# Four-layer graph network: the fourth layer's attention prepares each group one group sooner, and three matmuls a group go

## The diff under test

Each step that prepares a group runs one group sooner: while VectorE adds group g, it reads the edge values of group g + 4 (before: g + 3) and takes the maxima of g + 3 (before: g + 2); ScalarE copies the weights of g + 2 and exponentiates g + 3; TensorE transposes the weights of g + 2 ahead of the sums of g + 1, and the logits of g + 4 behind them. `corr` and `rsum` get four buffers instead of two. The three unread matmuls a group, and the waits in front of them, are gone. The ring of gathered rows keeps its five groups.

```diff
--- before.py
+++ after.py
@@ -239,8 +239,8 @@
         lane_no = sb("lane_no", [P, 1])
         att = sb("att", [P, 5, G])
         runmax = sb("runmax", [P, 2, 1 + G])
-        corr = sb("corr", [P, 2, G])
-        rsum = sb("rsum", [P, 2, G])
+        corr = sb("corr", [P, RG, G])
+        rsum = sb("rsum", [P, RG, G])
         ev = sb("ev", [P, G])
         bias = sb("bias", [P, 2, G])
         mv = sb("mv", [P, KC, 8])
@@ -289,7 +289,7 @@
         one_hot = cslot[0:T, 0:SLOTS]
         one_hot_3 = cslot[0:T, :]
         cols = att[:, :, :].rearrange("p i g -> p (i g)")
-        bins = corr[:, :, :].rearrange("p i g -> p (i g)")
+        bins = corr[:, 0:2, :].rearrange("p i g -> p (i g)")
         end_at = ends[:, 0, 2, :].bitcast(I32)
         Xf = X[:, :, :].rearrange("p t d -> p (t d)")
         job_xT = [None, z1[:, 0:2 * D], bc[:, 0:2, :].rearrange("p v d -> p (v d)")]
@@ -916,17 +916,19 @@
                 act.wait_ge(sem["mask_part"], g * G + G)
                 act.sem_inc(sem["mask_logit"], 1)
 
-            def exponentials(g, q):
+            def exponentials(g, r):
+
+                q = r % 2
 
 
                 wait(act, sem["bias_ready"], g + 1)
-                wait(act, sem["run_done"], g - 1)
-                wait(act, sem["added"], g * G + (3 * SUMS - G))
-                nc.scalar.activation(corr[:, q, :], att[:, 4, :], ACT.Exp).then_inc(sem["corr_ready"], 1)
+                wait(act, sem["run_done"], g - (RG - 1))
+                wait(act, sem["added"], g * G + (3 * SUMS - (RG - 1) * G))
+                nc.scalar.activation(corr[:, r, :], att[:, 4, :], ACT.Exp).then_inc(sem["corr_ready"], 1)
                 wait(act, sem["p_psum"], g)
                 for j in range(G):
                     nc.scalar.activation(probT[:, j, :], att_bank(q)[:, j * P:(j + 1) * P], ACT.Exp,
-                                         bias=bias[:, q, j:j + 1], accum_out=rsum[:, q, j:j + 1]).then_inc(sem["probT_ready"], 1)
+                                         bias=bias[:, q, j:j + 1], accum_out=rsum[:, r, j:j + 1]).then_inc(sem["probT_ready"], 1)
 
             def copy_probs(g, q):
                 wait(act, sem["p_psum"], g + 1)
@@ -957,12 +959,12 @@
                 inside = not isinstance(i, int) or i >= JOB_LAG
                 for k in range(RG):
                     g = i * RG + k
-                    if not last or k + 1 < RG:
-                        exponentials(g + 1, (k + 1) % 2)
-                    if not last or k + 1 < RG:
-                        copy_probs(g + 1, (k + 1) % 2)
+                    if not last or k + 2 < RG:
+                        copy_probs(g + 2, k % 2)
+                    if not last:
+                        mask_logits(g + 4)
                     if not last or k + 3 < RG:
-                        mask_logits(g + 3)
+                        exponentials(g + 3, (k + 3) % RG)
                     if k == 1 and inside:
                         if not isinstance(i, int) or i > JOB_LAG:
                             normalize_out(i - JOB_LAG - 1)
@@ -975,6 +977,10 @@
             exponentials(0, 0)
             mask_logits(2)
             copy_probs(0, 0)
+            exponentials(1, 1)
+            copy_probs(1, 1)
+            mask_logits(3)
+            exponentials(2, 2)
             all_rounds_3(act, attend_round)
             scale(NJ - 2)
             normalize_out(NJ - 3)
@@ -1191,11 +1197,6 @@
                         wait(pe, sem["added"], n - G + min(2, G - j))
                     nc.tensor.matmul(slot_sum(j), sel[:, q, j, :], ring_3[:, ring_slots_3(e), 0:D][:, j, :],
                                      start=True, stop=True).then_inc(sem["summed"], 1)
-
-            def keep_warm(bank):
-
-                nc.tensor.matmul(ps[:, bank, :].rearrange("p (j e) -> p j e", e=P), ident[:, :],
-                                 ident[:, :].rearrange("p (o e) -> p o e", o=1).to_broadcast([P, 4, P]), start=True, stop=True)
 
             def sums_round(r):
                 for k in quarters(r):
@@ -1351,24 +1352,21 @@
             turn_logits(0, 0)
             turn_logits(1, 1)
             turn_probs(0, 0)
+            turn_logits(2, 0)
+            turn_probs(1, 1)
             slot_sums_3(0, 0, 0, 0)
-            turn_logits(2, 0)
+            turn_logits(3, 1)
 
             def attend_round(i, b, u):
                 last = isinstance(i, int) and i == ITERS - 1
                 for k in range(RG):
                     g = i * RG + k
+                    if not last or k + 2 < RG:
+                        turn_probs(g + 2, k % 2)
                     if not last or k + 1 < RG:
-                        turn_probs(g + 1, (k + 1) % 2)
-                        wait(pe, sem["added"], g * G + (3 * SUMS + 2))
-                        keep_warm(0)
                         slot_sums_3(g + 1, (k + 1) % 2, *ring_group_3(b, u, k + 1))
-                    if not last or k + 3 < RG:
-                        turn_logits(g + 3, (k + 1) % 2)
-                    if not last or k + 1 < RG:
-                        wait(pe, sem["added"], (g + 1) * G + (3 * SUMS + 2))
-                        keep_warm(0)
-                        keep_warm(0)
+                    if not last:
+                        turn_logits(g + 4, k % 2)
             all_rounds_3(pe, attend_round)
 
 
@@ -2091,16 +2089,16 @@
                     if j % 2 == 0:
                         wait(dve, sem["summed"], slot_done(n, j))
                     wait(dve, sem["added"], n)
-                    v.scalar_tensor_tensor(dst, dst, corr[:, q, j:j + 1], slot_sum(j), ALU.mult,
+                    v.scalar_tensor_tensor(dst, dst, corr[:, k, j:j + 1], slot_sum(j), ALU.mult,
                                            ALU.add).then_inc(sem["added"], 1)
-                    if 2 <= j <= MAX_STEPS + 2 and (not last or k + 2 < RG):
-                        maxima(*after(i, k, 2), j - 2)
-                    if j == 3 and (not last or k + 3 < RG):
-                        edge_values(*after(i, k, 3), *ring_group_3(b, u, k + 3))
+                    if 2 <= j <= MAX_STEPS + 2 and (not last or k + 3 < RG):
+                        maxima(*after(i, k, 3), j - 2)
+                    if j == 3 and not last:
+                        edge_values(*after(i, k, 4), *ring_group_3(b, u, k + 4))
                 wait(dve, sem["run_done"], g)
                 dve.wait_ge(sem["probT_ready"], g * G + G)
                 c = bass.ds(i * R + (k * G + 1), G)
-                v.tensor_tensor_scan(wsum[:, c], corr[:, q, :], rsum[:, q, :], wsum[:, bass.ds(i * R + k * G, 1)],
+                v.tensor_tensor_scan(wsum[:, c], corr[:, k, :], rsum[:, k, :], wsum[:, bass.ds(i * R + k * G, 1)],
                                      ALU.mult, ALU.add).then_inc(sem["run_done"], 1)
 
             def weights_of(j):
@@ -2145,6 +2143,9 @@
             edge_values(0, 2, 0, 2)
             for s in range(MAX_STEPS + 1):
                 maxima(0, 1, s)
+            edge_values(0, 3, 0, 3)
+            for s in range(MAX_STEPS + 1):
+                maxima(0, 2, s)
             all_rounds_3(dve, attend_round)
             dve.wait_ge(sem["added"], 3 * SUMS + SLOTS3)
             dve.wait_ge(sem["run_done"], GROUPS3)
```

## The computation

```python
h = lrelu(node_features @ w_W + w_b)
edge_h = lrelu(edge_features @ ew_W + ew_b)
tgt, nbr = edge_index[0], edge_index[1]
e_ij = concatenate([h[tgt], h[nbr], edge_h], axis=-1) @ a_W + a_b
seg_max = segment_max(e_ij, tgt)
ex = exp(e_ij - seg_max[tgt])
alpha = ex / segment_sum(ex, tgt)[tgt]
out = lrelu(segment_sum(alpha * h[nbr], tgt))
x = layernorm(x + out)
```

## Baseline

| what | before |
|---|---|
| median of three runs | 5523.16 us |
| profiled execution: its own time, its span | 5518.38 us, 5516.6 us |
| busy: TensorE, VectorE, ScalarE, GpSimd | 3531.7, 3565.5, 1420.9, 3842.0 us |
| mean granted TensorE clock | 0.825 |
| first gather of the fourth layer starts | 4414.14 us |
| last gather of the fourth layer starts | 5459.6 us |

### One profiled run, no edit

One profiled execution on the slowest core, in us unless ns is written; L12 is line 12 of the kernel. 1 busy time (PEld: TensorE's weight loads), 2 busy tenths in 40 slices (PEclk: granted clock), 3 DMA queues, 4 the chain that ended last, 5 costly groups with the idle time before them and its releaser, 6 DMA issues. The chain is left out here.

```text
span 5516.6 us, 71085 instructions
## 1 busy us (share of the span) xinstructions
PE 3531.7 (64%) x14058; PEld 2617.4 (47%) x14058; DVE 3565.5 (65%) x11605; ACT 1420.9 (26%) x4446; POOL 3842.0 (70%) x4035
## 2 busy tenths in 40 slices
PE   5956892025555555666666656656667578888887
PEld 4634661014444443455555534444444445555554
DVE  9888887225555555566666655555554767878887
ACT  2111110000000000000000022222224356777776
POOL 0777777777777777777777757777773077777774
PEclk8978995567777777788887877787778789999999
DMA  4322330023333333333333333333331133444444
GB/s 115 84 50 64 80 87 22 2 58 111 112 110 111 113 111 106 107 113 110 111 112 110 109 90 105 105 105 105 105 105 49 52 104 109 112 113 112 111 114 74
DMA packets 257367, 520.93 MB, mean 94 GB/s; under 512 B 88218, under 2 KB 128622, under 8 KB 257140
## 3 DMA queue, kind: packets, MB, share of 16 engines
q0 software_dynamic: 179984, 423.92, 27.7%
q1 hardware_dynamic: 77155, 94.66, 5.8%
HBM read 483.72 MB, written 34.57 MB: 94 GB/s over the span
## 5 line engine op out<-in xcount | busy, mean ns | idle before, releaser
L661 POOL DMA_INDIRECT ZT<-table,meta_dst x1616 | 1540.9, 954 | 717.2 <-issue 335.1
L661 POOL DMA_INDIRECT ZT<-table,meta_src x1568 | 1484.8, 947 | 514.0 <-issue 322.3
L1182 PE MATMUL ps<-ZT,xT 128*128 128x256 f32 x4704 | 1533.1, 497 | 469.0 <-DMA ZT<-table,meta_src 313.4
L1182 PEld LDWEIGHTS ps<-ZT,xT 128*128 128x128 f32 x4704 | 1216.6, 261 | 791.8 <-issue 180.1
L1787 DVE TENSOR_TENSOR ACC<-ps,ACC 128x256 f32 x2352 | 998.5, 425 | 817.0 <-PE ps L1182 557.7
L620 POOL DMA_INDIRECT rec_src<-ZT x800 | 781.9, 977 | 364.5 <-issue 239.4
L1177 PE MATMUL ps<-ZT,sel_x 128*128 128x256 f32 x294 | 158.1, 635 | 699.4 <-DMA ZT<-table,meta_src 492.2
L2094 DVE SCALAR_TENSOR_TENSOR X<-X,corr,ps 128x256 f32 x832 | 397.8, 478 | 133.4 <-PE ps L1192 52.5
L1144 PE MATMUL ps<-ewW,xT 128*128 128x256 f32 x1600 | 452.3, 385 | 0.0
L1192 PE MATMUL ps<-ZT,xT 128*128 128x256 f32 x1664 | 403.8, 392 | 49.0 <-ACT xT L934 21.1
L1177 PEld LDWEIGHTS ps<-ZT,sel_x 128*128 128x128 f32 x294 | 63.9, 271 | 750.8 <-DMA ZT<-table,meta_src 284.6
(11 more groups left out here) (415 smaller groups left out, 4489.8 us busy)
## 6 DMA issues: line engine op xcount, KB each, us to landing
ACC<-in_edge_attr SPq DMA_DIRECT2D x200, 240.0 KB
ZT<-table,meta_dst POOLq DMA_INDIRECT x1616
ZT<-table,meta_src POOLq DMA_INDIRECT x1568
rec_src<-ZT POOLq DMA_INDIRECT x800
table<-X SPq DMA_DIRECT2D x98, 128.0 KB, 2.2
table<-ZT SPq DMA_DIRECT2D x49, 128.5 KB, 2.9
table<-z SPq DMA_DIRECT2D x12, 512.0 KB, 2.9
out<-X SPq DMA_DIRECT2D x48, 128.0 KB
```

The costliest lines, as they stand in the source:

```text
L661: pool.indirect_dma_start(rows[:, s % depth, 0:width], None, table[layer], bass.IndirectOffsetOnAxis(ap=ids[:, s, 0:1].bitcast(I32), axis= ...
L1182: nc.tensor.matmul(slot_sum(j), sel[:, k % 2, j, :], ring[:, (2 + k) % RG * G + j, 0:D], start=True, stop=True).then_inc(sem["summed"], 1)
```

## Timing with the edit

New time over old: 1.0014, so close to no change.

The changed kernel takes 5531.23 us (median, 5526.60 to 5534.23) against 5522.69 us before in the same series: a ratio of 1.0014, interval 1.0009 to 1.0019, so 5 to 10 us more. The profiled execution took 5531.9 us, with a span of 5530.1 us.

What follows compares the result with a forecast made beforehand. The prediction took the issue of gathers to bound the fourth layer's attention. To the time before it added nothing for the gathers, 5.2 us for eight more products and 1 us for a slower TensorE clock: 5529 us, range 5518 to 5546.

Steps and rivals of the forecast that it cites:

- nothing for the stretch of gathers: Fourth layer's gathers: all 832 stay at 1.26 us each, so 1046 us stay; looking further ahead saves only hidden waits.
- the 0.2% that had the largest chance: Whole kernel: a time within 0.2% of before, given a chance of 0.68.
- Gathers bound the stage: Fourth layer's attention: GpSimd's issue of gathers sets the pace, 1.26 us a gather, 10.0 us a group of eight.
- The end: Behind the last landing: eight more products, four pairs, cost 5.2 us, plus 1 us for a slower TensorE clock.
- the clock term: In the tail after the gathers: a slower TensorE clock adds 1 us.
- The other engines have room: Fourth layer: of 200 us VectorE is busy for 161, ScalarE 149, TensorE 168, none on the path setting the end.
- idle work beside the path: Fourth layer, TensorE: three of ten busy microseconds are matmuls nobody reads, not on the path that sets the end.
- 7.3 us of TensorE's work a group: Fourth layer without unread matmuls: at a clock of 0.79 a group takes TensorE 7.3 us, still under 10.
- The rival: Fourth layer: clock about 0.5, TensorE 11.5 us a group, about 5680 us; slower by over 0.2% had chance 0.28.
- The ring kept its slack: Fourth layer: the ring of five groups keeps about eight slots between the gathers and the sums.

## Looking back

### Why the prediction was right, and where its reasons were not

The forecast was 5529 us: the time before, nothing for the stretch of gathers, 5.2 us for eight more products behind the last landing and 1 us for a slower TensorE clock there. 5531.23 us were measured, 8.5 us above before (interval of the ratio 1.0009 to 1.0019), inside the range and within the 0.2% that had the largest chance. The mechanism was right, and one of its reasons was not: that nothing was lost in the stretch of gathers rested on an argument that failed when half of the change was run alone (3 and 4), so that part came out right with some luck.

The main cause of the 8.5 us: the stretch of 832 gathers was about as long as before (1046.9 us against 1045.5), and the end behind it grew. VectorE reads the last group's edge values while it adds an earlier group; it stands there until the rows have landed, and the change moved that place from group 100 to group 99. One more group of products and one step of the nodes' normalization now follow the landing. From VectorE's reading of the last group to the end of the span it was 41.8 us before and 49.1 us after. With the earlier preparation alone and the unread matmuls kept it was 48.3 us, and the kernel took 5529.59 us against 5519.49 before in that series (ratio 1.0016), so the order does most of it and not the missing matmuls.

1. Gathers bound the stage: right. A group took 10.06 us before and 10.08 us after, from the first to the last gather. With half the gathers left out the kernel before fell by 46 us and the changed one by some 71 us (one execution each), so the gathers did hold both. What a profile shows there is the issue: a gather is busy for 0.95 us, and its rows land 2.8 us after its issue in the median of the changed kernel, 11.2 us at most. The Trainium skill, "Perfetto Trace Analysis", section "DMA Instruction — SWDGE (GPSIMD)", says that such an instruction ends in the profile when the descriptors are made and not when the data has moved; the trace agrees, by those 0.95 and 2.8 us.

2. The end: right in kind, small in size. The sum had 5.2 us for eight more products plus 1 us for a slower TensorE clock, and 7.3 us were measured. Of these, 6.5 us stood in the end with the unread matmuls kept (48.3 against 41.8 us), and 0.8 us more without them. So the clock term was about right, as far as one profile each can say, and the term that was too small is the first. The extra group itself took 5.5 us (5495.58 to 5501.07). The missing term is the step that prepares the scaling of finished nodes: in the kernel before it fitted into the 8.0 us in which the last group's masks and logits are made anyway, and in the changed kernel it stands behind the maxima of the last group, in a gap between two groups of 2.4 us (5493.20 to 5495.58) instead of 0.6 (5486.97 to 5487.55). That is 1.8 us. Some of it is given back, since the masks and logits no longer have that step in their way: with the matmuls kept they took 6.8 us. In the changed kernel they took 8.0 us again, with 1.19 us in which VectorE waited for TensorE's transposed logits at a granted clock of 0.83. In the order of before, the missing matmuls alone made the end 3.5 us longer (45.3 against 41.8 us). Preparing the last group alone later again, on all three engines, brought the stretch behind the reading down to 43.3 us; but VectorE came to read later, and counted from the last gather 3.3 us were back of the 6.0 by which the end was longer than before the change, hardly more than such figures scatter.

3. "The other engines have room", argued from their busy time: this step failed, and only the other half of the change hid it. VectorE was busy for 8.1 us of a group's 10, but with half the gathers gone a group still took 9.5 us in the kernel before and 9.4 us in the changed one. Each group goes from ScalarE to TensorE to ScalarE to TensorE to VectorE, and each waits for the one ahead: in the kernel before with half the gathers, ScalarE stood for 104 of 500 us waiting for transposed weights. The room was 0.5 us a group before and 0.7 us after.

4. So the unread matmuls weren't idle work beside the path. With only them taken out of the kernel before, the granted clock between 4600 and 5400 us fell from 0.96 to 0.82, a group took 10.53 us, gathers waited up to 3.8 us for the ring, and the kernel took 0.93% longer (interval 0.78 to 1.08%, some 52 us). The clock as the cause of the slower loop is argued; no run changed it alone. The forecast's 7.3 us of TensorE's work a group, worked out from a clock of 0.79, were a sum of busy times and said nothing of how long its answers take in that chain. With the earlier preparation TensorE's answers have one group more before they are needed, and the same removal costs nothing that can be measured: the changed kernel and the one that keeps the matmuls stand at 1.0014 and 1.0016 to the kernel before. The clock was 0.90 there, not 0.79.

5. The clock itself: the profile grants a mean between 0.5 and 1.0, which are 1.2 and 2.4 GHz. The Trainium skill, "TensorE: Matmul & The Clock Gate", section "What's actually happening", has just these two levels and says that activity lifts the engine from the lower one. The trace of the kernel before agrees: of eight stretches of 1.25 us from 5100 us on, the first six were granted 1.00; in the sixth and seventh TensorE was busy for only 0.09 and 0.16 us, and the seventh was granted 0.86 and the eighth 0.50. Over 4600 to 5400 us the mean was 0.96 in the kernel before, with the engine busy for 84% of the time, 0.90 in the changed kernel, with 68%, and 0.82 in the kernel before without its unread matmuls, with 67%. The last two differ in clock at nearly the same busy share.

6. The rival, a kernel of about 5680 us by a clock of 0.5 in the whole stage, didn't come: 0.90 was granted. The ring kept its slack: no wait of a gather for the ring was longer than 0.3 us in the changed kernel.

### What to carry to other kernels

Looking further ahead in a stage that a queue of gathers paces had nothing to win by itself: it saved waits that the gathers hide, and it moved one more group behind the last landing. Busy time says which engine is full, not how much room there is; the room is found by taking the bound away, as here with half the gathers, which left 0.5 us a group, where busy times had promised 2. Two halves of a change that look free together may not be free apart: matmuls that nobody reads can be taken out where the order gives their engine time to be slow, and cost 0.9% where it doesn't.

### What the runs showed of the hardware

- Gathers of 128 rows by indirect DMA were issued one each 1.25 us (0.95 busy, 0.30 between) in every kernel, unless the ring held them; over all 832 it was 1.26 us on average in the kernels before and after.
- Without three matmuls a group TensorE's mean clock stayed at 0.90 in one order of the work and fell to 0.82 in another, at busy shares of 68 and 67%. So the busy share of the whole stage doesn't tell the clock here; what decides it was not tested.
- At the end of the gathers rows landed late: VectorE read the last group's edge values 15.2 us after the last gather had started before the change, and 15.4 us after it, with the 16 DMA engines busy for 91 and 96% of stretches of 20 us beside 41% in the middle of the stage. What fills them is the gathers' own queue: from 5435 to 5482 us it took 73.4% (1090 packets) before and 82.6% (1280 packets) after, against 38.6% (1794 packets) in 47 us from 5100 on, while the writes of finished nodes took 1.6%. That is about 0.5 us of an engine's time a packet instead of 0.16. In the changed kernel these last gathers took 9.7 us in the median from issue to landing. Why a packet takes three times as long there stays open.
